# Maxima of two latent layers from the queries' high part, with matmuls in the row halves of TensorE

## The diff under test

In L1 and L3, the maxima are taken from the high part of the queries alone: each of the three matmuls of a block covers 64 rows. The first and third use partitions 0 to 63, the second partitions 64 to 127, for which `q_twin` holds a copy of the high part; it is copied by a DMA for each batch, two batches' copies at a time. The first block of each batch waits for its copy. L0 keeps the matmuls as they were. The scores are computed as before.

```diff
@@ -703,6 +703,7 @@
         q_max = [net.h_high[0:DC + 1, i, :] for i in (0, 1)]
+        q_twin = None if rotation else [sb(f"q_twin{i}", [P, NQ], F32R) for i in (0, 1)]
@@ -715,6 +716,7 @@
         ones_set = sem("ones_set")
+        twin_in = [sem("twin_in0"), sem("twin_in1")]
@@ -778,19 +780,29 @@
                 rotation.wait_stores(sp)
                 return
+            def load_twin(b):
+                sp.dma_start(q_twin[b % 2][DC:P].bitcast(F32), net.q[0:DC, b, :].bitcast(F32)).then_inc(twin_in[b % 2], 16)
+
+            load_twin(0)
             load_low(0)
             load_max(0)
+            load_twin(1)
             load_keys(1)
             load_low(1)
             load_max(1)
             load_values(1)
             load_keys(2)
+            sp.wait_ge(max_mm, NM)
+            load_twin(2)
             for b in range(2, B):
 
                 sp.wait_ge(score_mm, 2 * TL * (b - 1))
                 load_low(b)
                 load_max(b)
                 if b + 1 < B:
+                    if b >= 2:
+                        sp.wait_ge(max_mm, NM * b)
+                        load_twin(b + 1)
                     load_keys(b + 1)
                 sp.wait_ge(pv_mm, TL * (b - 1))
                 load_values(b)
@@ -813,9 +825,13 @@
                 if b or j >= 2:
                     pe.wait_ge(max_done, NM * b + j if b else j - 1)
+                if j == 0 and q_twin:
+                    pe.wait_ge(twin_in[b % 2], 16 * (b // 2 + 1))
                 for c in range(3):
-                    last = nc.tensor.matmul((ps_s if apart else ps_max)[:, c, 0:MC], net.q[:, b, j * P:(j + 1) * P],
-                                            k_all[b % 3][:, c * MC:(c + 1) * MC], start=True, stop=True)
+                    rows = (slice(0, DC), slice(DC, P))[c % 2] if q_twin else slice(0, P)
+                    query = q_twin[b % 2][rows] if q_twin and c == 1 else net.q[rows, b]
+                    last = nc.tensor.matmul((ps_s if apart else ps_max)[:, c, 0:MC], query[:, j * P:(j + 1) * P],
+                                            k_all[b % 3][rows, c * MC:(c + 1) * MC], start=True, stop=True)
                 last.then_inc(max_mm, 1)
```

## What the kernel has to compute

```python
q_big = apply_rope(einsum('bshk,hkq->bshq', q_hk, w_kc_q), sin_q, cos_q)
kv_r = apply_rope(kv_c, sin_k, cos_k)
q_r = einsum('bshq,hqr->bhsr', q_big, W_qr)
k_r = einsum('bld,hdr->bhlr', kv_r, W_kr)
scores = einsum('bhsr,bhlr->bhsl', q_r, k_r)
attn = softmax(scores, axis=-1)
ctx_c = einsum('bhsl,bld->bhsd', attn, kv_r)
```

## The kernel as it stood

| | |
|---|---|
| time, median of 3 runs | 2601.43 us (2601.0 to 2603.98) |
| profiled execution, own time | 2592.42 us |
| profiled execution, span | 2590.7 us |
| mean granted TensorE clock | 0.921 |
| TensorE matmuls busy | 2385.9 us (92%) |
| TensorE weight loads busy | 1701.5 us (66%) |
| VectorE busy | 1554.0 us (60%) |
| ScalarE busy | 1081.5 us (42%) |
| GpSimd busy | 1275.4 us (49%) |

### Profiler output for the unedited kernel

How to read it: one execution, slowest core, us unless ns; L and a number is a source line. 1 busy time by engine, 2 the same in 40 slices (tenths; PEclk the granted TensorE clock), 3 DMA queues, 4 the chain that set the end, 5 groups by cost and what they waited for, 6 DMA issues and landing times. The chain is left out here.

```text
span 2590.7 us, 35542 instructions
## 1 busy us (share of the span) xinstructions
PE 2385.9 (92%) x12167; PEld 1701.5 (66%) x12167; DVE 1554.0 (60%) x1790; ACT 1081.5 (42%) x2118; POOL 1275.4 (49%) x729
## 2 busy tenths in 40 slices
PE   7899999985999989899999978896898999999878
PEld 5666666655999956566666656566665666666568
DVE  3578888844444467666767644443576676767334
ACT  3455565542444422144545521223321454545345
POOL 0078878850333335377777720001254577777413
PEclk9899999987999999799999987567998899999979
DMA  4222222202344412223232100102221322222023
GB/s 124 66 66 67 68 58 67 65 3 57 95 116 118 121 54 60 49 56 76 62 76 62 43 7 11 47 19 77 82 68 24 72 71 68 70 69 57 1 84 110
DMA packets 142054, 166.14 MB, mean 64 GB/s; under 512 B 69242, under 2 KB 114452, under 8 KB 141924
## 3 DMA queue, kind: packets, MB, share of 16 engines
q1 hardware_dynamic: 141924, 164.45, 25.1%
HBM read 130.06 MB, written 19.66 MB: 58 GB/s over the span
## 5 line engine op out<-in xcount | busy, mean ns | idle before, releaser
L983 DVE TENSOR_REDUCE L_neg_max<-L_ps_max 128x1 fp32r<-128x1500 f32 x327 | 561.5, 1717 | 304.8 <-PE L_ps_max L817 302.7
L1058 POOL TENSOR_TENSOR L_total<-L_total,L_prob 125x896 f32<-125x896 f32 x288 | 621.9, 2159 | 40.8 <-POOL L_total L1058 0.4
L941 ACT ACTIVATE L_prob<-L_ps_s 125x448 f32<-125x448 f32 x864 | 400.7, 563 | 316.4 <-PE L_ps_s L851 316.2
L849 PE MATMUL L_ps_s<-L_q,L_k_all 128*125 128x448 f32 x864 | 319.1, 369 | 0.0
L1058 POOL TENSOR_TENSOR L_total<-L_prob 125x896 f32<-125x896 f32 x48 | 109.5, 2281 | 287.0 <-ACT L_prob L941 287.0
L817 PE MATMUL L_ps_max<-L_k_all,L_q 128*128 128x500 f32 x747 | 230.1, 417 | 12.2 <-DVE L_neg_max L983 8.2
L851 PE MATMUL L_ps_s<-net_h_high,L_k_low 65*125 65x448 f32 x624 | 229.2, 367 | 0.0
L1058 POOL TENSOR_TENSOR L_total<-L_total,net_hT 125x896 f32<-125x896 f32 x96 | 209.2, 2179 | 13.4 <-POOL L_total L1058 0.5
L817 PEld LDWEIGHTS L_ps_max<-L_k_all,L_q 128*128 128x128 f32 x747 | 135.2, 194 | 107.1 <-issue 77.0
L851 PE MATMUL L_ps_s<-net_h_high,net_h_low 65*125 65x448 f32 x528 | 197.5, 374 | 0.0
L1524 POOL TENSOR_TENSOR L0f_hid<-L0f_prod,L0f_gate 128x448 f32<-128x448 f32 x72 | 89.3, 1246 | 208.9 <-DVE L0f_prod L1496 208.9
(11 more groups left out here) (437 smaller groups left out, 4878.8 us busy)
## 6 DMA issues: line engine op xcount, KB each, us to landing
L0f_gate<-gates SPq DMA_DIRECT2D x72, 224.0 KB
L_k_all<-kv_high SPq DMA_DIRECT2D x40, 375.0 KB
net_h_high<-L_q SPq DMA_DIRECT2D x48, 224.0 KB, 2.8
L3f_gate<-gates SPq DMA_DIRECT2D x16, 448.0 KB
net_cT<-in_L_xattn_Wq SPq DMA_DIRECT2D x24, 256.0 KB, 2.9
net_cT<-in_L_xattn_Wo SPq DMA_DIRECT2D x48, 128.0 KB, 2.3
rope_raw<-in_ctx SPq DMA_DIRECT2D x16, 375.0 KB
kv_rows<-rope_kv SPq DMA_DIRECT2D x16, 375.0 KB
```

The source lines that it names most:

```text
L849: nc.tensor.matmul(ps_s[0:KP, (n - 1) % 4, 0:CH], k_all[b % 3][:, t * KP:(t + 1) * KP], net.q[:, b, c * CH:(c + 1) * CH], start=True, stop ...
L941: nc.scalar.activation(prob[(TL * b + t) % NP][:, c * CH:(c + 1) * CH], ps_s[0:KP, (halves(b, t, c) - 1) % 4, 0:CH], ACT.Exp).then_inc(exp ...
L983: nc.vector.tensor_reduce(neg_max[b % 2][:, j:j + 1], three, AX.XY, ALU.max, negate=True).then_inc(max_done, 1)
L1058: nc.gpsimd.tensor_tensor(total[b % 2][:], prob[TL * b % NP] if t == 1 else total[b % 2][:], prob[(TL * b + t) % NP], ALU.add).then_inc(po ...
```

## Expected

TensorE's matmul queue was taken as the limit in the two rotated layers. The terms -51 + 23 + 7 + 6 gave -15 us, a little more if early weight loads hide changes: 2584 us, from 2555 to 2615.

## On the chip

Run time went up by 0.6%.

| | kernel before | with the change |
|---|---|---|
| time, median of 10 runs each | 2599.73 us (2591.03 to 2603.98) | 2612.61 us (2608.99 to 2619.69) |
| ratio | | 1.006, 95% interval 1.0045 to 1.0076 |
| span of the profiled execution | 2590.7 us | 2609.7 us |
| TensorE matmuls busy | 2385.9 us (92%) | 2392.6 us (92%) |
| TensorE weight loads busy | 1701.5 us | 1642.7 us |

The ratio makes the kernel 15.6 us slower (11.7 to 19.8). A faster kernel was forecast. The two profiled executions are 19.0 us apart, more than the medians, because the one of the kernel before (2592.42 us) lies at the fast end of its runs; so a few us between two single traces can come from the spread alone.

What follows compares the result with a forecast made beforehand.

Steps and rivals of the forecast that it cites:

- 51 us saved and 36 us paid: L1 and L3: hidden matmuls save 51 us; mode changes cost 23, late second starts 7, first loads 6.
- That a change costs 0.09 us: TensorE, whole-array to halved matmuls: 0.09 us each, from a block of 0.78 us against 0.69; 23 us in all.
- Eight changes a batch: Maxima blocks in L1 and L3: eight new mode changes a batch, 0.72 us a batch, 23 us in all.
- weights loaded early might hide some changes: TensorE mode changes: early weight loads may hide some, making the saving a little more than 15 us.
- That matmuls in the row halves overlap: Maxima blocks: the second matmul runs beside the first; the rival without overlap gives 2630 us, no separate chance given.
- sixteen column-half matmuls: Evidence for overlap: sixteen records at 1209.43 take 3.18 us together, although each lasts 0.547.
- That a hidden matmul is worth 0.23 us, less 0.03 for a late second start: Maxima blocks: seven a batch save 1.61 us, 51 us over 32 batches; late second starts cost 7 us.
- That the first load costs 3 us a layer: Start of L1 and L3: first maxima wait for batch 0's query copy, about 3 us each, 6 in all.
- The stretch that was called one batch: Rotated layers: in 24.80 us TensorE is busy throughout at full clock; VectorE 17.13, ScalarE 11.91, GpSimd 19.34.
- The side case in which the changes cost nothing: Mode changes in L1 and L3 cost nothing: 2560 us; no separate chance given.

## Review

### Why the prediction was wrong

**The main cause.** The forecast was 51 us saved and 36 us paid, 15 us faster; measured were 15.6 us slower (11.7 to 19.8). The saving was nearly right, and the price of changing between whole-array and row-half matmuls was half of the real one. With the same row-half matmuls run one after the other, so that the changes are paid and nothing overlaps, the kernel took 2644.98 us, 48.8 us more than the kernel before (27.51 us a batch against 25.87). That is the price of the changes, 1.64 us a batch where 0.72 was forecast. The overlap gives back 1.54 us a batch. The two nearly cancel (25.97 us a batch against 25.90 with both), so the gain is gone. With the measured terms the sum is +49 - 46 + 6 for the waits, 9 us slower. The other 7 or so of the measured 15.6 us no term covers; see below.

**That a change costs 0.09 us: wrong, and this is the step that failed.** It was read from the distance between two starts at one block before a 64-column matmul, 0.78 us against 0.69. A matmul that opens a new mode starts about 0.09 us late and then lasts 0.10 us longer, so the matmul behind it starts late too. A change has to be read from the last start before it to the second start behind it: 1.47 us against 1.09 us for two changes between whole array and row halves. It was also another kind of change that was read; by the same reading, the one at that block, from the whole array to the column halves, costs 0.14 us, and the way back 0.20 us. Eight changes a batch were counted; the traces have eight of 0.19 to 0.20 us and a ninth of 0.09 us, before small matmuls, where only the late start shows. In 30 batches 1.64 us each are 49 us, not 23. The forecast also allowed that weights loaded early might hide some changes. They were not loaded early: at a change the new weights start to load together with their own matmul, 0.29 us behind the start of the matmul in front, while with whole-array matmuls alone they start together with the matmul in front. The Trainium skill, "TensorEngine Tiling (Array Packing)", section "Key Properties", says that changing the tiling mode drains the engine. The traces agree, and here it cost 0.38 to 0.39 us for two changes.

**That matmuls in the row halves overlap: right, but not by the evidence given.** The pair starts 0.004 us apart, and the third matmul starts 0.33 us behind the first, instead of 0.46 before the change and 0.55 in the row halves one after the other. The Trainium skill, "TensorE: Matmul & The Clock Gate", section "The mechanism", says that tiles in different row groups run at the same time and start about 4 ns apart; this case's trace agrees. The forecast argued from sixteen column-half matmuls that take 3.18 us although each lasts 0.547. They do start in pairs, but each pair starts 0.376 us behind the one before, and from the first to the block behind them it is 1212.54 - 1209.43 = 3.11 us, 0.19 us for each:

```profile
1212.54 0.95 PE L817 MATMUL L_ps_max<-L_k_all,L_q 128*128 128x500 f32 x3
```

A whole-array matmul of the same 448 columns takes 0.205 us from start to start. So the column halves overlap and save almost nothing, and they were no reason to expect a whole matmul to be hidden in the row halves. That it was hidden all the same is partly luck.

**That a hidden matmul is worth 0.23 us, less 0.03 for a late second start: right.** 0.22 us a block were measured, in 7 blocks a batch; the second start cost next to nothing. The total of 51 us was slightly high: only 30 of the 32 batches gain in full, 46 us. The first seven blocks of a layer wait for VectorE's reductions of 1.7 us, and in L1 the eighth block started 12.8 us behind the first instead of 13.8.

**That the first load costs 3 us a layer: right.** TensorE's idle time in front of the first block grew by 2.9 us in L1 and 3.0 us in L3. With the loads and waits alone and the matmuls as before, the kernel took 2605.3 us, 7.5 us more (3.1 to 11.7), so little beside the waits is shown. Behind the wait the granted clock of the first 40 us was 0.67 instead of 0.70 to 0.72, and the attentions took 2 us more each; but in a kernel with no wait and no change ahead of that point L1 had 0.67 and 2 us more as well, so this can be the spread between executions. In the changed kernel the clock there was 0.59 in L1, where the attention took 5.0 us more, and 0.74 in L3, where it took 0.6 us less. With the change in L3 alone it was 0.61 in L3, which took 4.2 us more.

**What no term had.** Of the 19.0 us between the two traces, about 7 lie between L1 and L3, in code that the change does not touch, beside the 3.0 us of L3's wait. All traces together, each against the 488.8 us of that stretch in the kernel before; the last column is read from the traces' clock records:

| kernel | stretch from L1 to L3, beyond its own wait or delay | at half clock in it |
|---|---|---|
| kernel before | 0 | 201.4 us |
| with the change | +6.8 us | 221.9 us |
| the change, no copy and whole matmuls in the first batch | +7.0 us | 221.9 us |
| loads and waits alone, whole matmuls | +4.2 us | 211.6 us |
| row halves without overlap | -1.1 us | 201.4 us |
| the change in L3 alone | -1.3 us | 204.8 us |
| kernel before, delay of 2.25 us behind L1 | +3.2 us | 211.6 us |
| kernel before, delay of 1.20 us behind L1 | -1.7 us | 208.2 us |

So the larger losses go with more time at half clock, and not with the row halves: two kernels without any lost 4.2 and 3.2 us, and the one with all the changes of mode lost nothing. By the medians the delay of 2.25 us cost 7.8 us (4.2 to 11.4), more than its length, and that of 1.20 us 2.1 us (-2.1 to 6.2). So a shift ahead of the stretch can cost more than itself. Each row is one execution, though, and one program alone is not steady: 25 runs of the kernel before took 2590.54 to 2610.31 us, at granted clocks of 0.922 down to 0.915. What makes the clock fall at other places, the instant at which the stretch starts or idle time ahead of it, and whether the changed kernel always loses 7 us there, stays open. The kernel with no wait and whole matmuls in the first batch still took 11.2 us more (6.5 to 15.8), so the wait for the copy is not the larger part of the 15.6 us.

**Where the time went, in the trace:** 2.8 us later start of L1, 5.0 us in L1's attention, 9.8 us between L1 and L3 (3.0 of them wait), -0.6 us in L3's attention, 2.0 us behind it; together 19.0 us.

**The batch.** The stretch that was called one batch, 24.80 us, was 1.1 us short of one. It did not enter the sum, which counted blocks. The side case in which the changes cost nothing adds up to 2563 us, not 2560.

### What to carry to other kernels

Matmuls in the row halves do run side by side, but entering and leaving that mode cost about 0.2 us each here, and one hidden matmul of 500 columns gives 0.22 us. A single pair between whole-array matmuls loses 0.16 us; where a neighbour is in the column halves already, only one change is new, and a block gained about 0.04 us. Put as many pairs as there are between entering and leaving the mode, or leave the array whole: by these numbers two pairs in a row would give 0.44 us for 0.39, an estimate that no run here tried. Price a change of mode from the last start before it to the second start behind it, never from a single distance. Before you take an overlap from a trace, divide the time from start to start by the number of matmuls and compare it with that of matmuls that don't overlap. And when two kernels differ by less than 0.5%, look at the granted clock of the stages that the change does not touch before you put the difference down to it.

### What the runs showed of the hardware that was not expected

- A change between whole-array and row-half matmuls costs 0.19 to 0.20 us, with or without overlap, half of it before the first matmul's start and half in its duration. Before matmuls of 128 columns only the first half, 0.09 us, showed. At half clock the opening matmul lasted 0.73 us where its neighbours lasted 0.58.
- At such a change the weights are not loaded ahead: their load starts with the matmul that uses them, 0.29 us behind the start of the matmul in front.
- The pair's second weight load did not delay it: both weight loads and both matmuls started within 0.005 us of each other.
- Matmuls of 448 columns in the two column halves start in pairs 0.007 us apart, but a pair takes 0.376 us, against 0.41 for two whole-array matmuls one after the other.
- A delay of 2.25 us between two stages cost 7.8 us (4.2 to 11.4) by the medians, and its trace had the granted clock of the next stage at 0.78 instead of 0.79 over nearly 500 us. The runs of a single program spread over as much.
